# The weight split of slot 11, moved ahead of the head's own work on ScalarE and GpSimd

## What was changed

In slot 11 the split of WO unit 3 now stands first, on ScalarE (high part) and on GpSimd (low part), as in the slots before it. No work is added or removed, and all other slots keep their order. `SIDE_BY_SIDE` still decides other things elsewhere and keeps its value.

```diff
@@ gpsimd
             for s in range(HEADS):
-                if s in SIDE_BY_SIDE and split_in_slot(s) is not None:
+                if split_in_slot(s) is not None:
                     low_part(split_in_slot(s))
                 if s + 2 < HEADS:
                     normalise(s + 2)
-                if s not in SIDE_BY_SIDE and split_in_slot(s) is not None:
-                    low_part(split_in_slot(s))
@@ scalar
             for s in range(HEADS):
-                if s in SIDE_BY_SIDE and split_in_slot(s) is not None:
+                if split_in_slot(s) is not None:
                     high_part(split_in_slot(s))
                 if k2_of_slot(s) is not None:
                     k2_head(k2_of_slot(s))
                 probs_head(s)
                 if s + 2 < HEADS:
                     exponentials(s + 2)
-                if s not in SIDE_BY_SIDE and split_in_slot(s) is not None:
-                    high_part(split_in_slot(s))
                 if s:
                     output_head(s - 1)
```

## The computation

```python
q2 = (q @ wiq.T + biq).reshape(N, H, D).transpose(1, 0, 2)
k2 = (k @ wik.T + bik).reshape(N, H, D).transpose(1, 0, 2)
v2 = (v @ wiv.T + biv).reshape(N, H, D).transpose(1, 0, 2)
...
scores = jnp.einsum('hnd,hmd->hnm', q2, k2) * scale + mask[None]
attn = jax.nn.softmax(scores, axis=-1)
out = jnp.einsum('hnm,hmd->hnd', attn, v2)
out = out.transpose(1, 0, 2).reshape(N, OUT_F)
return out @ wo.T + bo
```

## Where the time went without the edit

| what | before |
|---|---|
| median of 3 runs | 334.23 us |
| the profiled execution | 334.16 us, span 332.4 us |
| TensorE, matmuls | 316.7 us busy (95%) |
| VectorE | 260.5 us busy (78%) |
| ScalarE | 172.8 us busy (52%) |
| GpSimd | 171.0 us busy (51%) |
| granted TensorE clock, mean | 0.994 of full speed |
| chain that ended last | PE 84%, DVE 8%, ACT 5% |

### Profiler output for the unedited kernel

One profiled execution on the slowest core, in us unless ns is written; L12 is line 12 of the kernel. 1 busy time (PEld: TensorE's weight loads), 2 busy tenths in 40 slices (PEclk: granted clock), 3 DMA queues, 4 the chain that ended last, 5 costly groups with the idle time before them and its releaser, 6 DMA issues.

```text
span 332.4 us, 5191 instructions
## 1 busy us (share of the span) xinstructions
PE 316.7 (95%) x1865; PEld 293.2 (88%) x1866; DVE 260.5 (78%) x454; ACT 172.8 (52%) x284; POOL 171.0 (51%) x177
## 2 busy tenths in 40 slices
PE   4799999999999999999999999999998999999992
PEld 3699998888999999999999999999997778888760
DVE  4999999878477767848999377999988753768686
ACT  2834553243333345527333688988998753414620
POOL 5695686767776576500088546554874650200004
PEclk9999999999999999999999999999999999999997
DMA  7779535685837667799333552244325200000005
GB/s 282 274 267 343 215 127 189 158 288 107 296 105 148 257 180 208 178 260 276 127 126 128 141 172 78 54 112 110 102 75 175 65 0 2 0 0 1 2 2 189
DMA packets 28312, 48.37 MB, mean 146 GB/s; under 512 B 13712, under 2 KB 18688, under 8 KB 28288
## 3 DMA queue, kind: packets, MB, share of 16 engines
q1 hardware_dynamic: 23984, 40.92, 39.5%
q10 hardware_dynamic: 2096, 4.72, 4.5%
q0 software_dynamic: 2208, 2.42, 3.3%
HBM read 38.58 MB, written 3.96 MB: 128 GB/s over the span
## 4 chain that ended last, share of the span: by engine, by line
PE 84%; DVE 8%; ACT 5%; issue 1%; DMA 1%; DVEq 0%; ACTq 0%
PE psum L519 23%; PE psum L521 22%; PE psum L520 22%; PE psum L649 4%; PE psum L623 2%; PE psum L624 2%; ACT probs L910 2%; DVE pT_lo L1268 2%; PE psum L664 1%; PE psum L663 1%; DVE probs L1140 1%; PE psum L790 1%; PE psum L814 1%; DVE ffn_out L1442 1%; DMA rows<-x_rows 1%
## 5 line engine op out<-in xcount | busy, mean ns | idle before, releaser
L844 ACT ACTIVATE w_hi<-raw 128x1024 fp32r<-128x1024 f32 x56 | 58.7, 1055 | 22.3 <-PE psum L521 15.8
L423 POOL TENSOR_TENSOR w_lo<-raw,w_hi 128x1024 fp32r<-128x1024 f32 x20 | 50.4, 2528 | 29.3 <-ACT w_hi L844 26.3
L459 POOL DMA_INDIRECT layer<-staged x48 | 52.3, 1089 | 24.3 <-issue 10.7
L521 PE MATMUL psum<-xT_hi,w_lo 128*128 128x384 f32 x184 | 61.9, 336 | 0.0
L519 PE MATMUL psum<-xT_hi,w_hi 128*128 128x384 f32 x184 | 61.9, 336 | 0.0
L520 PE MATMUL psum<-xT_lo,w_hi 128*128 128x384 f32 x184 | 61.9, 336 | 0.0
L1046 DVE TENSOR_TENSOR w_lo<-raw,w_hi 128x1024 fp32r<-128x1024 f32 x36 | 46.0, 1279 | 11.1 <-ACT w_hi L844 10.8
L485 POOL TENSOR_SCALAR probs<-probs,row_inv 128x384 f32<-128x384 f32 x48 | 27.3, 586 | 34.1 <-DVE row_inv L1147 34.1
L521 PE MATMUL psum<-yT_hi,w_lo 128*128 128x384 f32 x128 | 43.1, 337 | 0.0
L519 PE MATMUL psum<-yT_hi,w_hi 128*128 128x384 f32 x128 | 43.0, 336 | 0.0
L520 PE MATMUL psum<-yT_lo,w_hi 128*128 128x384 f32 x128 | 43.0, 336 | 0.0
(11 more groups left out here) (186 smaller groups left out, 675.4 us busy)
## 6 DMA issues: line engine op xcount, KB each, us to landing
raw<-weights SPq DMA_DIRECT2D x56, 512.0 KB, 4.3
ffn_raw<-w_gate_up ACTq DMA_DIRECT2D x6, 512.0 KB, 4.8
layer<-picked SPq DMA_DIRECT2D x3, 576.0 KB, 6.5
rows<-x_rows SPq DMA_DIRECT2D x3, 512.0 KB, 4.1
k_hi<-k_hi SPq DMA_DIRECT2D x16, 96.0 KB, 2.2
k_lo<-k_lo SPq DMA_DIRECT2D x16, 96.0 KB, 2.2
ffn_raw<-w_down ACTq DMA_DIRECT2D x4, 352.0 KB, 5.7
out_rows<-rows SPq DMA_DIRECT2D x5, 256.0 KB, 2.0
```

Source lines behind the costliest of these rows:

```text
L423: pool.tensor_tensor(w_lo[:, r, :], raw[r][:], w_hi[:, r, :].bitcast(F32), ALU.subtract) \
L459: pool.indirect_dma_start(layers[g], bass.IndirectOffsetOnAxis(ap=staged[b][:, 0, g:g + 1], axis=0), staged[b][:, 1, g:g + 1], None).then_ ...
L521: return pe.matmul(out_ap, a_lo, b_hi, start=False, stop=last)
L844: act.activation(w_hi[:, r, :], raw[r][:], ACT.Copy).then_inc(hi_split, 1)
```

## Timing with the edit

About level: a run takes 0.27% less time than it did.

The changed kernel takes 333.33 us (median of 10 runs, 333.18 to 333.68) against 334.26 us (10 runs) for the kernel before on the same chip: 0.93 us less, a ratio of 0.9973 with a 95% interval of 0.9965 to 0.9981. The two profiled executions took 334.16 us before and 333.24 us after; their spans are 332.4 and 331.5 us.

What follows compares the result with a forecast made beforehand. TensorE was taken to set the pace in most of the heads' stage, with the chain through ScalarE and VectorE around slots 11 and 12. Forecast: 334.23 - 0.85 = 333.4 us, range 333.1 to 334.0.

Steps and rivals of the forecast that it cites:

- The main cause: Slot 11, ScalarE: moving the 0.95 us copy from before head 10's output brings that output 0.95 less 0 to 0.13 us sooner.
- The copy fits into ScalarE's idle time but for about 0.1 us: ScalarE before head 11 is turned: the 1.04 us copy goes into 0.97 us of idle time, about 0.1 us over.
- That rest: ScalarE, slot 11: the roughly 0.1 us of copy beyond the idle time delays head 13's exponentials a little, 0 to 0.13 us.
- GpSimd's subtraction fits ahead of the normalisation: GpSimd, idle 254.39 to 257.17: the 2.40 us subtraction ends near 256.8, before the normalisation is released.
- VectorE and TensorE can follow, and nearly all of the gain lasts: After head 10's output: VectorE and head 13's turning follow, TensorE loses 0.33 us of idle; 0.85 us gain lasts.
- The way to the other side: Late unit or buffer puts the 1.04 us copy before head 11's high part; head 12's turning slips about 0.4 us: 334.65 us.

## Review

### Why the prediction was right, and where it was not

The forecast was 333.4 us, a gain of 0.85 us; the kernel took 333.33 us, a gain of 0.93 us. By the interval of the ratio the gain lies between 0.64 and 1.17 us, so the times alone do not tell 0.93 from 0.85 us; the traces do. (Turning a head is TensorE's transposing of its probabilities. The output of a head is first taken by ScalarE as a high part, and VectorE needs that for the low part.)

- **The main cause: the copy of the weights' high part (0.95 us) stood ahead of the output of head 10 on ScalarE, and that output was on the chain.** It was forecast so, and it holds. With only ScalarE's copy moved to the front the kernel took 333.45 us against 334.35 us; with the copy merely swapped behind that output, 333.37 against 334.35 us; with another 0.73 us of copying put ahead of that output, 334.96 against 334.23 us. From the start of the turning of head 11 to that of head 13 TensorE's timeline has 9.84 us before and 8.88 us after, 0.96 us less.
- **The copy fits into ScalarE's idle time but for about 0.1 us.** Right: 1.06 us of work went into 0.97 us, and the high part of head 11 starts 1.37 us behind the turning of its head instead of 1.24 us.
- **That rest delays the exponentials of head 13, by up to 0.13 us.** This step missed, and with it the size of the sum: the delay was nothing. The exponentials start 2.40 us behind the turning of head 11 in both kernels. Before, they start 1.16 us behind the start of the high part of head 11, which takes 1.14 us; after, 1.03 us, so that the two overlap by 0.11 us and the rest of 0.13 us disappears. So the output of head 10, forecast to come 0.82 to 0.95 us sooner, came 0.97 us sooner in the traces: it starts 5.17 us behind the turning of head 11 before and 4.20 us after. Why the two operations overlap after and not before stays open. It is not that the maximum came too late before: an exponential that has to wait for its maximum starts 0.60 us behind the start of that maximum (249.75 to 250.35 in the trace after), and by that the first of head 13 could have started at 254.16 + 0.60 = 254.76 us before, 0.18 us ahead of the end of the high part. One slot later in the kernel after, the first exponential of head 14 has the same 0.18 us (258.63 + 0.60 = 259.23, where the high part ends at 259.41), and it does overlap, by 0.11 us. The Trainium skill, "ScalarE: Activation LUTs", section "What ACT_TABLE_LOAD costs", says that ACTIVATEs back to back overlap by about 93 ns; the trace agrees in some places, with 0.11 us here after and 0.09 us between the copy and the output of head 10 before, and differs in others, as here before, where the exponential starts 0.02 us behind the end of the high part; there the measurement decides.
- **GpSimd's subtraction fits ahead of the normalisation.** Right: it runs from 254.39 to 256.80 us, and the normalisation starts at 257.20 us. But this half of the change is worth nothing in time: with it alone the kernel took 334.27 us against 334.35 us.
- **VectorE and TensorE can follow, and nearly all of the gain lasts.** Right: TensorE's wait of 0.33 us for the values of head 11 is gone, the turning of head 13, which had waited 0.28 us for VectorE, follows TensorE's own work without a wait, and 0.92 us of lead is still there at the turning of head 15.
- **The way to the other side, a unit or a buffer that comes late,** did not happen: the copy starts 0.03 us behind the end of the output of head 9. What such a delay would cost (334.65 us was forecast) no run shows.

### What to carry to other kernels

On an engine that works in program order, look for work with a late deadline that stands ahead of work that the chain waits for. Such an engine can be half idle (ScalarE is busy for 52% of the span) and still set the time, and here a swap of two operations gave back about what the first held of the chain. To size the swap, follow the freed result through each engine to the first place where something else ends last; to find out which half of a paired move pays, move each half alone.

### What the runs showed of the hardware that was not expected

ScalarE often starts an operation 0.09 to 0.11 us ahead of the end of the one before it, but not always: the exponentials of head 13 start 0.11 us ahead of the end of the high part of head 11 after the change and 0.02 us behind it before. That the inputs have long been there does not settle it. The copy's raw unit had landed by 245 us in both orders that follow (its load was issued at 240.9 us or earlier, and the loads there landed within 4.2 us). With the copy swapped behind the output of head 10 it starts 0.10 us ahead of that output's end (257.32 us against 257.42 us); behind the output of head 9 in the changed kernel it starts 0.03 us after the end (252.89 us against 252.86 us). What decides it is not shown, but a delay of 0.13 us in one operation can vanish in the next in this way. The GpSimd subtraction of 128x1024 for WO unit 3 took 2.38 to 2.43 us in every kernel here, wherever it was put, and VectorE's maxima of head 14 took 0.55 to 0.56 us each with it beside them or without.
